# Eight-core decoder layer: fillers beside three turns, two weight sums moved to VectorE, a flip moved ahead, one copy moved to ScalarE

## The chip, the cores and the metric

The kernel runs on all 8 cores of one Trainium2 chip, four to a die. Each core works on one batch element by itself; nothing is exchanged between cores. The metric is the device time of the slowest core in microseconds.

## What is computed

One decoder layer on x (8, 256, 128), one batch element per core, three blocks with a residual each:

```python
x = x + self_attention(layernorm(x))     # 16 heads of 8, causal; plus skip_gain*eye - centre_gain*uniform
x = x + cross(layernorm(x), ctx, ctx)    # q,k,v from a spline ("KAN") layer, rotary embedding, 16 heads
x = x + ffn(layernorm(x))                # silu(gate) * up, down; int32 weights scaled by 1/127

def kan_linear(x, base_w, spline_w, spline_scaler):     # x = concat(q, k, v) = concat(normed x, ctx, ctx)
    base = silu(x2) @ base_w.T
    bases = b_splines(x2, grid)                         # 8 basis functions of each input
    sw = spline_w * spline_scaler[..., None]
    return base + bases.reshape(n, -1) @ sw.reshape(out, -1).T
```

The inputs k and v of the spline layer are the same ctx, so their weights can be added once: for each of the 8 bases, w1 * scaler1 + w2 * scaler2 is formed on the chip, and the product with ctx is then made once.

## The kernel before

The order of work is written out by hand for each engine, and semaphores join the engines. The 256 tokens are two tiles t of 128 rows. The names that matter here:

- **SyncE** issues every load from one queue, in program order (L689 to L711). `spl(r, k)` is a piece of the spline weights, r = 0 for x, 1 and 2 for the two copies of ctx; each piece holds two of the eight bases. Then come `base` (L704), the scaler for x, the pieces for x, and what the later blocks need.
- **GpSimd** prepares the weights. For each of the 8 bases in `PLANE_ORDER` it scales the piece of r = 1 and that of r = 2 (L735) and adds them (L744, which releases one step of `kan_w_ready[1]`). After the fourth basis it waits for `base`, adds two of its parts (L747) and halves them (L749). Then it scales the eight bases for x and halves their base part (`kan_w_ready[0]`), prepares a few output weights, and makes the base inputs silu(ctx) and silu(x) for each tile (`pool_silu`, L538 and L540).
- **TensorE** works through self-attention in units: scores, turns of the probabilities (`pe_turn`, L333), products with the values (L378), turning back (`pe_turn_out`, L397), the flip of the normalised output (`pe_flip`, L411), projection (`project_out`, L975 and L976). Between these stand the spline products of ctx, `kan_qk` for queries and keys (L985, 4 instruction records for a step) and `kan_values` (L996, 2 records for a step). Each step of ctx waits for its step of `kan_w_ready[1]` and for its input plane. Then come the transposes of the second norm (L233), the spline products of x, and the base step `[4]` of ctx and x, which waits for silu.
- **VectorE** and **ScalarE** share the copies of turned units from PSUM to SBUF (`dve_out` L350, `act_out` L356), with the list of those that ScalarE takes given as `(6, 10)` at L617. VectorE also takes row maxima, divisions, norms, residuals (L1177) and spline planes (L571 to L596); ScalarE takes exponentials, squares, clips and the copies of norms.
- `warm_up` issues TensorE products of a block of zeros, `idle_in`, into a bank that is overwritten later.

Of the kernel before, what the change touches and what calls it, by code (L numbers as in the profile page):

```python
# [11 lines left out]
BF16 = mybir.dt.bfloat16  # L12
# [86 lines left out]
def build(nc, a, out):  # L99
    with ExitStack() as ctx:  # L100
# [44 lines left out]

        idle_in = sb("idle_in", [P, 512], BF16)
        exp_table = sb("exp_table", [P, 1])
# [4 lines left out]
        def kan_w(n, c):  # L152
# [5 lines left out]

        ld = {n: sem("ld_" + n) for n in ("x", "first", "qk_w", "masks", "attn", "uniform", "ctx", "scaler", "scaler_x", "base",
                                          "rope", "mask_q", "out", "ffn")}  # L160
# [6 lines left out]
        ctx_v_scaled = sem("ctx_v_scaled")  # L167
        base_summed = sem("base_summed")
        kan_w_ready = [sem(f"kan_w_ready{n}") for n in range(2)]
        out_w_ready = sem("out_w_ready")  # L170
# [3 lines left out]
        def warm_up(pe, n, bank, start=True):  # L174

            for _ in range(n):
                nc.tensor.matmul(bank[:], idle_in[:, 0:P], idle_in[:], start=start, stop=True, skip_group_check=True)  # L177

# [433 lines left out]
        def by_lanes(t):  # L612
# [3 lines left out]
                                 1.0, [*banks[0:3], banks[6]], banks[3:5], banks[5], banks[2], [banks[5], banks[3]], [(banks[5], 0), (banks[5], 0)],  # L616
                                 (6, 10), (x2_added.sem, 1))  # L617
        cross = CrossAttention("cross", by_lanes(0) + by_lanes(1),
# [64 lines left out]
        with nc.Block() as block:  # L683
            @block.sync
            def _(sp):
# [8 lines left out]
                sp.dma_start(ctx_t[:], a["ctx_t"]).then_inc(ld["ctx"], 16)  # L694
                sp.dma_start(scaler[:, 1:3], a["scaler"][:, 1:3]).then_inc(ld["scaler"], 16)
                load_splines(1, 0)
                load_splines(2, 0)
                load_splines(1, 1)
# [19 lines left out]
            def _(pool):  # L718
# [20 lines left out]
                for i, c in enumerate(PLANE_ORDER):  # L739
                    scale(1, c, kan_w(1, c), ctx_scaled)  # L740
                    scale(2, c, spl[:, 2, c], ctx_v_scaled)
                    pool.wait_ge(ctx_scaled, i + 1)
                    pool.wait_ge(ctx_v_scaled, i + 1)
                    nc.gpsimd.tensor_tensor(kan_w(1, c), kan_w(1, c), spl[:, 2, c], ALU.add).then_inc(kan_w_ready[1], 1)  # L744
                    if i == 3:
                        pool.wait_ge(ld["base"], 16)
                        nc.gpsimd.tensor_tensor(base[:, 1], base[:, 1], base[:, 2], ALU.add).then_inc(base_summed, 1)  # L747
                        pool.wait_ge(base_summed, 1)
                        nc.gpsimd.tensor_scalar(kan_w(1, NB), base[:, 1], 0.5, None, ALU.mult).then_inc(kan_w_ready[1], 1)  # L749
# [29 lines left out]
            def _(act):  # L779
# [79 lines left out]
                self_att.act_exp(act, 11)  # L859
                self_att.act_out(act, 10)  # L860
                self_att.act_values(act, 1, 0)
                act.wait_ge(ctx_kan.masked.sem, NB)
# [78 lines left out]
            def _(pe):  # L941
# [31 lines left out]
                def project_out(t):  # L973
                    await_(pe, self_att.flipped_out, t)
                    nc.tensor.matmul(proj_place[t], extra_t[:, t], w_proj, start=True, stop=False)  # L975
                    nc.tensor.matmul(proj_place[t], self_att.o_feat[:, t], w_proj, start=False, stop=True).then_inc(self_proj.sem, 1)  # L976

                def kan_qk(source, w, t, steps, sides=range(2)):

                    for i in steps:  # L980
                        c = STEPS[i]
                        source.pe_wait(pe, t, i)
                        pe.wait_ge(kan_w_ready[w], i + 1)
                        for n in sides:
# [5 lines left out]
                def kan_values(source, w, t, steps):  # L990

                    for i in steps:
                        c = STEPS[i]
                        source.pe_wait(pe, t, i)
                        pe.wait_ge(kan_w_ready[w], i + 1)
                        last = nc.tensor.matmul(kan_v[t], source.planes[t][:, c], kan_w(w, c)[:, 2 * D:3 * D],  # L996
                                                start=(source is ctx_kan and i == t == 0), stop=False, skip_group_check=True)
# [50 lines left out]
                for u in range(3):  # L1048
                    self_att.pe_turn(pe, u)
                self_att.pe_scores(pe, 4, 5, 6, 7)  # L1050
                self_att.pe_turn(pe, 3)
# [23 lines left out]
                kan_qk(ctx_kan, 1, 0, range(5, 7))  # L1075
                self_att.pe_turn_out(pe, 1)
                kan_qk(ctx_kan, 1, 0, range(7, 9))
                self_att.pe_flip(pe, 1)
                kan_values(ctx_kan, 1, 0, range(0, 2))
                project_out(1)  # L1080
                kan_values(ctx_kan, 1, 0, range(2, 4))
                norm2.pe(pe, 0)
# [81 lines left out]
            def _(dve):  # L1164
                def self_q_copies(t):
                    dve.wait_ge(q_projected, t + 1)
                    for l in range(HL - 1 + t):
                        nc.vector.tensor_scalar(self_att.q[:, l, t], q_place[t], bias_q, col(f"scaled_lane{l}"),
                                                ALU.add, ALU.mult).then_inc(q_by_dve, 1)

                def centre():
                    await_(dve, self_att.v_ready, NT - 1)
# [39 lines left out]
                self_att.dve_out(dve, 1)  # L1212
                self_att.dve_out(dve, 2)
                self_att.dve_max(dve, 4)
                self_att.dve_out(dve, 3)
# [18 lines left out]
                ctx_kan.dve_planes(dve, 0, 1)  # L1234
                self_att.dve_out(dve, 11)
                norm2.dve_steps(dve, 0, range(0, 2))
# [133 lines left out]
```

## Time and profile before

| | us |
|---|---|
| median of 3 runs | 108.47 (108.19 to 108.47) |
| profiled execution, device time | 108.2 |
| its span on the slowest core (core 3) | 106.4 |
| spans of the other cores | 104.7 to 106.1 |
| busy on core 3: TensorE, VectorE, ScalarE, GpSimd | 92.4, 79.1, 64.8, 53.9 |

The span runs from the first to the last instruction of a core; the device time is 1.8 us longer than the longest span. All times below are microseconds from a core's span start. Matmuls overlap, so the time from one group's start to the next one's is what a group costs. A line number is that of the kernel before. "Granted clock" 1.00 is 2.4 GHz, 0.50 is 1.2 GHz.

### The profile page before, as it was taken

Reading aid. Unit: us, or ns where it says so; the run is one execution under the profiler, and the core shown is the slowest. Engines: PE = TensorE matmul, PEld = TensorE weight load, DVE = VectorE, ACT = ScalarE, POOL = GpSimd, SP = SyncE. Lnnn points to the kernel's source line nnn. Section 1 sums busy time; section 2 is a strip of 40 time slices with the busy share of each in tenths; the row PEclk is TensorE's granted clock in tenths of the full one; section 3 lists DMA queues with packets and bytes.
Section 4 is the critical chain, followed back from the end, with each engine's and each line's share of the span. In section 5 each row is a group of like instructions: output and inputs, shape, how many; then the busy total and the mean of one; then the engine's idle time right before and its main releaser. Section 6 shows DMA issues by size and latency. Waiting matters only on the chain.

```text
span 106.4 us, 2572 instructions; the slowest of 8 cores (104.7 to 106.4 us)
## 1 busy us (share of the span) xinstructions
PE 92.4 (87%) x873; PEld 71.3 (67%) x873; DVE 79.1 (74%) x286; ACT 64.8 (61%) x180; POOL 53.9 (51%) x74
## 2 busy tenths in 40 slices
PE   5999979689996849999999999998987969888891
PEld 2367537466774649999999797875754738555590
DVE  1938974849989855983998499969489798897641
ACT  5029993798985213949910365978849958471230
POOL 7140599999999999999420059990000110300000
PEclk9999999999999995799999999999999999999999
DMA  2699999999994000000000000000000000000001
GB/s 76 125 267 232 300 283 333 328 316 339 325 294 156 9 3 6 0 0 0 0 6 0 0 3 0 0 6 0 0 6 0 0 3 0 6 0 0 0 0 52
DMA packets 5581, 9.24 MB, mean 87 GB/s; under 512 B 448, under 2 KB 4672, under 8 KB 5568
## 3 DMA queue, kind: packets, MB, share of 16 engines
q1 hardware_dynamic: 5568, 9.08, 29.3%
q8 instruction: 7, 0.11, 0.4%
q14 instruction: 6, 0.05, 0.2%
HBM read 8.95 MB, written 0.13 MB: 85 GB/s over the span
## 4 chain that ended last, share of the span: by engine, by line
PE 35%; POOL 23%; ACT 13%; DVE 10%; DMA 8%; issue 4%; SPq 3%; POOLq 0%; DVEq 0%; ACTq 0%
POOL spl L735 14%; PE bank L985 14%; DMA spl<-in_spline 8%; POOL spl L744 8%; ACT probs L320 6%; PE bank L996 5%; PE bank L298 4%; DVE bank L467 3%; ACT keys L356 3%; PE bank L177 2%; PE bank L1018 2%; PE bank L333 2%; ACT ctx_kan_u L511 1%; PE bank L1027 1%; PE bank L1022 1%
## 5 line engine op out<-in xcount | busy, mean ns | idle before, releaser
L735 POOL TENSOR_TENSOR spl<-spl,scaler 128x384 f32<-128x384 f32 x24 | 23.4, 998 | 4.1 <-DMA spl<-in_spline 4.1
L333 PE MATMUL bank<-first,probs 128*128 128x128 f32 x112 | 18.7, 286 | 2.2 <-ACT keys L356 1.4
L320 ACT ACTIVATE probs<-bank,cross_row_max 128x256 f32<-128x256 f32 x32 | 13.4, 494 | 6.7 <-DVE cross_row_max L467 6.6
L333 PEld LDWEIGHTS bank<-first,probs 128*128 128x128 f32 x112 | 12.4, 140 | 7.3 <-ACT keys L356 2.5
L350 DVE COPY keys<-bank 128x512 f32<-128x512 f32 x18 | 12.3, 687 | 3.8 <-PE bank L333 3.8
L177 PE MATMUL bank<-idle_in 128*128 128x512 bf16 x43 | 14.0, 447 | 1.2 <-DVE idle_in L1203 1.2
L467 DVE CUSTOM_DVE_ANT_0 bank<-bank,mask_q 128x256 f32<-128x256 f32 x32 | 12.5, 458 | 2.1 <-PE bank L298 2.1
L320 ACT ACTIVATE probs<-bank,self_row_max 128x128 f32<-128x128 f32 (+1 forms) x32 | 11.0, 453 | 0.9 <-DVE self_row_max L445 0.9
L985 PE MATMUL bank<-ctx_kan_planes,spl 128*128 128x128 f32 x64 | 9.5, 301 | 2.0 <-POOL spl L744 2.0
L538 POOL TENSOR_TENSOR ctx_kan_planes<-ctx_kan_planes,cross_o_feat 128x128 f32<-128x128 f32 x2 | 0.9, 456 | 19.0 <-ACT ctx_kan_planes L505 19.0
L985 PEld LDWEIGHTS bank<-ctx_kan_planes,spl 128*128 128x128 f32 x64 | 8.7, 214 | 2.5 <-DVE ctx_kan_planes L596 2.1
L445 DVE TENSOR_REDUCE self_row_max<-bank 128x2 f32<-128x512 f32 (+1 forms) x12 | 7.7, 683 | 2.2 <-PE bank L298 2.2
L744 POOL TENSOR_TENSOR spl<-spl 128x384 f32<-128x384 f32 x8 | 8.0, 997 | 1.1
L177 PEld LDWEIGHTS bank<-idle_in 128*128 128x128 bf16 x43 | 4.8, 114 | 5.4 <-issue 3.0
L237 ACT ACTIVATE norm_xt<-bank 128x128 f32<-128x128 f32 x6 | 1.7, 278 | 10.9 <-PE bank L233 10.9
L985 PE MATMUL bank<-x_kan_planes,spl 128*128 128x128 f32 x64 | 8.1, 278 | 0.0
L985 PEld LDWEIGHTS bank<-x_kan_planes,spl 128*128 128x128 f32 x64 | 7.5, 192 | 0.2
L1012 PEld LDWEIGHTS bank<-kan_wo,ctx_kan_planes 128*128 128x128 f32 x36 | 4.9, 191 | 2.5 <-issue 2.3
L767 POOL TENSOR_SCALAR cross_q<-q_roped,first 128x128 f32<-128x128 f32 x4 | 2.3, 604 | 8.4 <-DVE q_roped L1190 8.4
L1012 PE MATMUL bank<-kan_wo,ctx_kan_planes 128*128 128x128 f32 x36 | 5.6, 282 | 0.7 <-DVE ctx_kan_planes L580 0.7
L356 ACT ACTIVATE keys<-bank 128x512 f32<-128x512 f32 x10 | 6.2, 616 | 0.0
L378 PE MATMUL bank<-keys,self_v_aug 128*32 128x128 f32 x96 | 3.9, 277 | 1.8 <-DVE keys L350 1.1
(148 smaller groups left out, 205.5 us busy)
## 6 DMA issues: line engine op xcount, KB each, us to landing
spl<-in_spline SPq DMA_DIRECT2D x12, 384.0 KB, 11.3
out_w<-in_out_w SPq DMA_DIRECT2D x1, 640.0 KB, 12.9
base<-in_base SPq DMA_DIRECT2D x1, 576.0 KB, 13.3
rope_c<-in_rope SPq DMA_DIRECT2D x1, 576.0 KB, 13.3
ffn_i<-in_ffn SPq DMA_DIRECT2D x1, 576.0 KB, 13.7
scaler<-in_scaler SPq DMA_DIRECT2D x1, 384.0 KB, 5.1
uniform<-in_uniform SPq DMA_DIRECT2D x1, 256.0 KB, 10.1
mask_q<-in_mask_q SPq DMA_DIRECT2D x1, 256.0 KB, 11.2
```

What stands on the lines that cost most here:

```text
L177: nc.tensor.matmul(bank[:], idle_in[:, 0:P], idle_in[:], start=start, stop=True, skip_group_check=True)
L320: nc.scalar.activation(probs[u % len(probs)][:, at], self.score_bank(u)[:, at], ACT.Exp, bias=self.row_max[t][:, h:h + 1], scale=self.sign ...
L333: last = nc.tensor.transpose(o[:, c:c + P], probs[u % len(probs)][:, (n * nk + kt) * P:(n * nk + kt + 1) * P], ident)
L350: nc.vector.tensor_copy(dst, src).then_inc(self.out_by_dve, 1)
L356: nc.scalar.activation(dst, src, ACT.Copy).then_inc(self.out_by_act, 1)
L445: nc.vector.tensor_reduce(self.row_max[t][:, h:h + len(ls)], self.score_bank(u)[:].rearrange("p (n k) -> p n k", n=len(ls)), AX.X, ALU.max ...
L467: nc.vector.tensor_tensor_reduce(o[:, n, :], o[:, n, :], mask_q[:, t], -1.0, -LEAST, ALU.add, ALU.min, self.row_max[t][:, h:h + 1]).then_i ...
L735: nc.gpsimd.tensor_tensor(dst, spl[:, r, c], scaler[:, r], ALU.mult).then_inc(done, 1)
L744: nc.gpsimd.tensor_tensor(kan_w(1, c), kan_w(1, c), spl[:, 2, c], ALU.add).then_inc(kan_w_ready[1], 1)
L985: last = nc.tensor.matmul(kan_place[t][n], kan_w(w, c)[:, n * D:(n + 1) * D], source.planes[t][:, c], start=(source is ctx_kan and i == 0 ...
L996: last = nc.tensor.matmul(kan_v[t], source.planes[t][:, c], kan_w(w, c)[:, 2 * D:3 * D], start=(source is ctx_kan and i == t == 0), stop=F ...
L1012: last = nc.tensor.matmul(out_place[t], out_kan.planes[t][:, c], kan_wo[:, c, :], start=(i == 0), stop=(i == KP - 1), skip_group_check=True)
```

## The change

- `idle_in` shrinks from 512 to 128 columns; the filler reads it four times through a broadcast. Two fillers are added behind each of the first three turns.
- The scaler for r = 1 and r = 2 is loaded by two transfers instead of one, the second behind the first piece of splines.
- The sums for the first two bases go from GpSimd (L744) to VectorE, behind `dve_out(2)`. They release a semaphore of their own, which the first two steps of the ctx products wait for; the counts of `kan_w_ready[1]` shift by two.
- The turned unit 11 is copied by ScalarE, behind unit 10, not by VectorE.
- On TensorE the flip and the projection of tile 1, with four `kan_values` steps, stand ahead of `kan_qk(ctx_kan, 1, 0, range(7, 9))`, which waits for the last two weight sums.

```diff
-                nc.tensor.matmul(bank[:], idle_in[:, 0:P], idle_in[:], start=start, stop=True, skip_group_check=True)
+                nc.tensor.matmul(bank[:].rearrange("p (n q) -> p n q", n=4), idle_in[:], idle_in[:].unsqueeze(1).broadcast_to([P, 4, P]), start=start, stop=True, skip_group_check=True)
...
-                                 (6, 10), (x2_added.sem, 1))
+                                 (6, 10, 11), (x2_added.sem, 1))
...
-                sp.dma_start(scaler[:, 1:3], a["scaler"][:, 1:3]).then_inc(ld["scaler"], 16)
+                sp.dma_start(scaler[:, 1], a["scaler"][:, 1]).then_inc(ld["scaler"], 16)
                 load_splines(1, 0)
+                sp.dma_start(scaler[:, 2], a["scaler"][:, 2]).then_inc(ld["scaler_v"], 16)
                 load_splines(2, 0)
...
                     scale(1, c, kan_w(1, c), ctx_scaled)
+                    if i == 0:
+                        pool.wait_ge(ld["scaler_v"], 16)
                     scale(2, c, spl[:, 2, c], ctx_v_scaled)
-                    pool.wait_ge(ctx_scaled, i + 1)
-                    pool.wait_ge(ctx_v_scaled, i + 1)
-                    nc.gpsimd.tensor_tensor(kan_w(1, c), kan_w(1, c), spl[:, 2, c], ALU.add).then_inc(kan_w_ready[1], 1)
+                    if i >= 2:
+                        pool.wait_ge(ctx_scaled, i + 1)
+                        pool.wait_ge(ctx_v_scaled, i + 1)
+                        nc.gpsimd.tensor_tensor(kan_w(1, c), kan_w(1, c), spl[:, 2, c], ALU.add).then_inc(kan_w_ready[1], 1)
...
                 self_att.act_out(act, 10)
+                self_att.act_out(act, 11)
...
+                def weights_wait(w, i):
+                    if w and i < 2:
+                        pe.wait_ge(first_kan_w_ready, i + 1)
+                    else:
+                        pe.wait_ge(kan_w_ready[w], i - 1 if w else i + 1)
...
                     self_att.pe_turn(pe, u)
+                    warm_up(pe, 2, banks[5])
...
+                kan_values(ctx_kan, 1, 0, range(0, 2))
+                self_att.pe_flip(pe, 1)
+                kan_values(ctx_kan, 1, 0, range(2, 4))
+                project_out(1)
                 kan_qk(ctx_kan, 1, 0, range(7, 9))
-                self_att.pe_flip(pe, 1)
-                kan_values(ctx_kan, 1, 0, range(0, 2))
-                project_out(1)
-                kan_values(ctx_kan, 1, 0, range(2, 4))
...
+                def first_sums():
+                    for i, c in enumerate(PLANE_ORDER[:2]):
+                        dve.wait_ge(ctx_scaled, i + 1)
+                        dve.wait_ge(ctx_v_scaled, i + 1)
+                        nc.vector.tensor_tensor(kan_w(1, c), kan_w(1, c), spl[:, 2, c], ALU.add).then_inc(first_kan_w_ready, 1)
...
                 self_att.dve_out(dve, 2)
+                first_sums()
...
-                self_att.dve_out(dve, 11)
```

How the instructions stand on GpSimd, from its first scaling to the sum of `base`, before:

```order
L735 TENSOR_TENSOR spl<-spl,scaler 128x384 x2
L744 TENSOR_TENSOR spl<-spl 128x384
L735 TENSOR_TENSOR spl<-spl,scaler 128x384 x2
L744 TENSOR_TENSOR spl<-spl 128x384
L735 TENSOR_TENSOR spl<-spl,scaler 128x384 x2
L744 TENSOR_TENSOR spl<-spl 128x384
L735 TENSOR_TENSOR spl<-spl,scaler 128x384 x2
L744 TENSOR_TENSOR spl<-spl 128x384
L747 TENSOR_TENSOR base<-base 128x384
```

and now (L737 are the scalings, L749 the sums, L752 the sum of `base`):

```order
L737 TENSOR_TENSOR spl<-spl,scaler 128x384 x6
L749 TENSOR_TENSOR spl<-spl 128x384
L737 TENSOR_TENSOR spl<-spl,scaler 128x384 x2
L749 TENSOR_TENSOR spl<-spl 128x384
L752 TENSOR_TENSOR base<-base 128x384
```

Two of the four sums ahead of `base` are gone; from `base` on, GpSimd's list is the same as before.

On TensorE, from the values of the last group of self-attention to the second norm's first transpose, before:

```order
L378 MATMUL bank<-keys,self_v_aug 32x128 x16
L985 MATMUL bank<-ctx_kan_planes,spl 128x128 x4
L397 MATMUL bank<-first,o_group 128x128 x4
L985 MATMUL bank<-ctx_kan_planes,spl 128x128 x4
L411 MATMUL bank<-first,o_tok 128x128
L996 MATMUL bank<-spl,ctx_kan_planes 128x128 x2
L975 MATMUL bank<-attn_w,extra_t 128x128
L976 MATMUL bank<-attn_w,self_o_feat 128x128
L996 MATMUL bank<-spl,ctx_kan_planes 128x128 x2
L233 MATMUL bank<-first,norm_xn 128x128
```

and now (L997 is `kan_qk`, L1008 `kan_values`, L412 the flip, L981 and L982 the projection):

```order
L379 MATMUL bank<-keys,self_v_aug 32x128 x16
L997 MATMUL bank<-ctx_kan_planes,spl 128x128 x4
L398 MATMUL bank<-first,o_group 128x128 x4
L1008 MATMUL bank<-spl,ctx_kan_planes 128x128 x2
L412 MATMUL bank<-first,o_tok 128x128
L1008 MATMUL bank<-spl,ctx_kan_planes 128x128 x2
L981 MATMUL bank<-attn_w,extra_t 128x128
L982 MATMUL bank<-attn_w,self_o_feat 128x128
L997 MATMUL bank<-ctx_kan_planes,spl 128x128 x4
L234 MATMUL bank<-first,norm_xn 128x128
```

The flip, four steps of `kan_values` and the projection now stand ahead of the two `kan_qk` steps that wait for the last weights; behind the transpose L234 the order is unchanged.

## Rows read from the trace of the kernel before

**Rows 1.** Cores: span, mean granted TensorE clock.

```profile
core 0: 105.8 us, clock 0.984
...
core 3: 106.4 us, clock 0.984
...
core 6: 105.9 us, clock 0.999
core 7: 106.1 us, clock 0.984
```

**Rows 2.** Timeline, core 3, GpSimd: start, length, line, tiles, [idle before].

```profile
24.12 1.00 POOL L747 TENSOR_TENSOR base<-base 128x384 f32<-128x384 f32 x1
...
37.62 0.99 POOL L744 TENSOR_TENSOR spl<-spl 128x384 f32<-128x384 f32 x1
...
49.24 0.46 POOL L540 TENSOR_TENSOR ctx_kan_planes<-ctx_kan_planes,ctx_t 128x128 f32<-128x128 f32 x1
...
51.14 0.46 POOL L540 TENSOR_TENSOR x_kan_planes<-x_kan_planes,norm_xt 128x128 f32<-128x128 f32 x1
```

**Rows 3.** One line's instructions, core 3, the load of base: ns; us to landing.

```profile
L704 SPq DMA_DIRECT2D base<-in_base x1: 959/959/959, 10.6 to 10.6; - x1
...
DMA to landing us min/median/max: 13.3/13.3/13.3
```

**Rows 4.** Timeline, core 6, GpSimd.

```profile
24.06 1.00 POOL L747 TENSOR_TENSOR base<-base 128x384 f32<-128x384 f32 x1 [0.30 <-DMA base<-in_base]
...
51.16 0.46 POOL L540 TENSOR_TENSOR x_kan_planes<-x_kan_planes,norm_xt 128x128 f32<-128x128 f32 x1
```

**Rows 5.** Timeline, core 6, TensorE.

```profile
38.73 0.68 PE L985 MATMUL bank<-ctx_kan_planes,spl 128*128 128x128 f32 x4 [1.61 <-POOL spl L744]
...
40.88 0.27 PE L233 MATMUL bank<-first,norm_xn 128*128 128x128 f32 x1
40.99 1.95 PE L985 MATMUL bank<-ctx_kan_planes,spl 128*128 128x128 f32 x16
...
49.73 0.71 PE L985 MATMUL bank<-ctx_kan_planes,base 128*128 128x128 f32 x4
...
51.67 0.71 PE L985 MATMUL bank<-x_kan_planes,base 128*128 128x128 f32 x4
```

**Rows 6.** Timeline, core 3, TensorE.

```profile
15.80 0.61 PE L432 MATMUL bank<-masks 128*128 128x256 bf16 x4 [0.71 <-ACT probs L320]
...
38.76 0.68 PE L985 MATMUL bank<-ctx_kan_planes,spl 128*128 128x128 f32 x4 [1.95 <-POOL spl L744]
...
52.14 0.61 PE L985 MATMUL bank<-x_kan_planes,base 128*128 128x128 f32 x4
```

**Rows 7.** Timeline, TensorE, the same wait on core 7, then on core 4.

```profile
38.84 1.19 PE L985 MATMUL bank<-ctx_kan_planes,spl 128*128 128x128 f32 x4 [2.35 <-POOL spl L744]
...
38.93 0.68 PE L985 MATMUL bank<-ctx_kan_planes,spl 128*128 128x128 f32 x4 [1.90 <-POOL spl L744]
```

**Rows 8.** Stretches, cores 0, 3, 7, 4: PE, PEld, DVE, ACT, POOL busy, clock, DMA.

```profile
16.09:19.50 3.41, 3.41 (x24) 2.47 (x23) 0.78 (x2) 0.72 (x2) 3.27 (x4) 0.50 1.05 318
...
40.28:43.69 3.41, 3.41 (x19) 3.41 (x18) 2.64 (x12) 1.74 (x6) 3.41 (x5) 0.50 0.02 5
...
38.32:41.73 3.41, 2.89 (x13) 2.92 (x14) 0.00 (x0) 0.86 (x3) 3.41 (x5) 0.50 0.01 2
...
40.00:44.00 4.00, 4.00 (x37) 3.92 (x36) 2.92 (x13) 3.01 (x10) 4.00 (x5) 1.00 0.01 4
```

**Rows 9.** Timeline, core 3, VectorE.

```profile
17.50 0.69 DVE L445 TENSOR_REDUCE self_row_max<-bank 128x2 f32<-128x512 f32 x1 [1.68 <-PE bank L298]
...
40.87 0.29 DVE L1177 TENSOR_TENSOR first<-first,bank 128x128 f32<-128x128 f32 x1 [2.18 <-PE bank L976]
```

**Rows 10.** One line's instructions, VectorE: L1195 on core 3, L220 on core 6; ns min/median/max.

```profile
L1195 DVE TENSOR_TENSOR spl<-spl,bank x1: 555/555/555, 99.8 to 99.8; 128x384 f32<-128x384 f32 x1
...
L220 DVE TENSOR_SCALAR norm_xn<-first,norm_v x6: 341/347/1140, 5.4 to 98.6; 128x128 f32<-128x128 f32 x6
```

More of the change, by code:

```diff
@@ L143, in build @@
         ffn_i = sb("ffn_i", [P, 3, FT * P], I32)
-        idle_in = sb("idle_in", [P, 512], BF16)
+        idle_in = sb("idle_in", [P, P], BF16)
         exp_table = sb("exp_table", [P, 1])
@@ L157, in build @@
         ffn_w = sb("ffn_w", [P, 3, FT * P])
-        ld = {n: sem("ld_" + n) for n in ("x", "first", "qk_w", "masks", "attn", "uniform", "ctx", "scaler", "scaler_x", "base",
+        ld = {n: sem("ld_" + n) for n in ("x", "first", "qk_w", "masks", "attn", "uniform", "ctx", "scaler", "scaler_v", "scaler_x", "base",
                                           "rope", "mask_q", "out", "ffn")}
@@ L168, in build @@
         base_summed = sem("base_summed")
+        first_kan_w_ready = sem("first_kan_w_ready")
         kan_w_ready = [sem(f"kan_w_ready{n}") for n in range(2)]
@@ L982, in kan_qk @@
                         source.pe_wait(pe, t, i)
-                        pe.wait_ge(kan_w_ready[w], i + 1)
+                        weights_wait(w, i)
                         for n in sides:
@@ L994, in kan_values @@
                         source.pe_wait(pe, t, i)
-                        pe.wait_ge(kan_w_ready[w], i + 1)
+                        weights_wait(w, i)
                         last = nc.tensor.matmul(kan_v[t], source.planes[t][:, c], kan_w(w, c)[:, 2 * D:3 * D],
```

## The prediction

> **What bounds the kernel now.** I read the spans first: the slowest core ends at 106.4, and cores 0, 3, 6 and 7 end between 105.8 and 106.4 [rows 1]. Then I read the GpSimd timeline, since it has almost no gap between 12 and 52 us. On core 3 GpSimd starts the sum of `base` at 24.12, its last ctx weight sum at 37.62, silu of ctx tile 0 at 49.24 and silu of x tile 0 at 51.14 [rows 2]. That last one ends at 51.60, so from the start of the `base` sum to the x silu GpSimd needs 27.48 us of work in one piece, none of which the change touches.
>
> TensorE hangs on that piece twice. It waits for the last weight sum (1.95 us on core 3, 1.61 on core 6 [rows 5, 6]), and it waits for silu: on core 6 the x silu ends at 51.16 + 0.46 = 51.62 [rows 4] and TensorE's x base step starts at 51.67 [rows 5]. From that step TensorE is busy up to the cross-attention, and the end follows at a fixed distance: 105.9 - 51.67 = 54.2 on core 6 and 106.4 - 52.14 = 54.3 on core 3 [rows 1, 5, 6]. So a core ends 54.2 us behind its **x base step**, which stands on GpSimd's x silu (core 6), or 0.5 us behind it where TensorE is late (core 3: 52.14 against 51.60).
>
> Core 3 is late because of its clock. Behind its wait of 1.95 us the granted clock is 0.50, the 1.2 GHz level, from 40.28 to 43.69; core 7 waited 2.35 and had 0.50 from 38.32 to 41.73; core 4 waited 1.90 and stayed at 1.00, and so did core 6 (mean clock 0.999) with 1.61 [rows 1, 5 to 8]. Core 0 has its 0.50 earlier, 16.09 to 19.50, in the turns [rows 8].
>
> **The change part by part.** The profiled execution took 108.2 us, 1.8 more than its longest span; it lies at the low end of the three runs (median 108.47). The sum is made against 108.2.
>
> *Two sums leave GpSimd.* A sum takes 0.99 [rows 2], and the wait for its two scalings about 0.1, so GpSimd reaches `base` 2 x 1.09 = 2.2 us earlier: 24.12 - 2.2 = 21.9 on core 3. But `base` isn't there yet. Its load is issued at 10.6 and lands 13.3 later, at 23.9 [rows 3]. Before, that was hidden by 0.2 us; core 6 already waited 0.30 for it, with its sum at 24.06 [rows 4]. GpSimd will now wait about 2 us for this load, and everything behind moves by 24.12 - 23.97 = 0.15 on core 3 and by 0 on core 6. The load can't come earlier, since the same bytes stand ahead of it in the queue. So of 2.2 us about 0.1 arrives.
>
> *Scaler in two transfers.* One more issue on SyncE's queue, the bytes unchanged. The trace has no such split here. If the transfers behind are limited by bytes it costs 0, if one issue slot counts, at most about 0.4 (a load issue of this queue takes no less before the queue backs up; that of `base` takes 0.96 [rows 3]); it may also save nothing, as the second scaling waits for a spline piece in any case. I take 0, since the issues are already backed up at `base`.
>
> *Two sums on VectorE.* Nearest row: a 128x384 add with one operand in PSUM, 0.56 [rows 10]. Two make 1.1, in the 1.68 us in which VectorE waits ahead of the row maximum at 17.50 [rows 9]; cost 0. Queued behind them are that maximum and `dve_out(3)`, for which ScalarE and TensorE wait. What could make it dearer shows on core 6: L220 takes 0.35 by itself and 1.14 once, beside GpSimd [rows 10], 0.8 more. With 0.8 on both, the sums take 2.7 and the maximum starts 1.0 late; self-attention has that much room, as TensorE waits for GpSimd at its end in any case. So 0 to 0 at the end, but TensorE's arrival may move by up to 1 us (below). The Trainium skill ("SBUF — State Buffer", "SBUF: two separate sides") says that a VectorE instruction with two SBUF inputs and a GpSimd one that reads SBUF lock each other out for a whole instruction. The long L220 agrees in kind; by that rule the late case is the likelier, and GpSimd loses about 1 us too, in its new wait for `base`.
>
> *Fillers, small `idle_in`.* Six products in a stage where TensorE waits for ScalarE, 0.71 us ahead of the masks at 15.80 [rows 6]. They keep the clock up where core 0 lost it [rows 8]. Core 0 still reached GpSimd's gate in time (its end, 105.8, is that of the undisturbed cores), so this is worth 0; if a pair were not covered it would delay the next turn by under 0.5, again ahead of GpSimd.
>
> *Unit 11 by ScalarE, flip ahead.* The first takes a copy off VectorE. The second puts four `kan_values` steps, flip and projection into the wait for the last weights: on core 6 the stretch from 38.73 to the norm transpose at 40.88 was 2.15 [rows 5]; now only one step stands between (four records, a quarter of the 1.95 of sixteen in the same rows, 0.49), so the transpose comes 1.7 us earlier. VectorE's 2.18 us ahead of the residual [rows 9] goes too.
>
> **What is late next.** From the transpose to the ctx base step TensorE took 49.73 - 40.88 = 8.85 on core 6 [rows 5], of which some 0.5 were short waits for VectorE. Moved 1.7 earlier it arrives at 47.5 to 48.1. But silu of ctx still ends at 49.7 (core 3: 49.24 + 0.46 [rows 2]), and GpSimd has not moved. So **TensorE now waits 1.6 to 2.2 us for silu**, then does six records of base products (0.7 by the 1.95 for sixteen), and the same twice over with waits of about 0.25, as GpSimd's silus follow 0.95 apart (49.24 and 51.14 with one between [rows 2]). The gap that was closed at 38 us opens again at 48, and its length is of the kind that dropped the clock on cores 3 and 7 and not on cores 4 and 6.
>
> There it is dearer than at 38, since no wait for GpSimd follows. A drop lasts 3.4 us [rows 8] and work in it runs at half speed: it loses up to 1.7. The short waits (0.5) and a drop that begins inside the gap take some back: 0.9 to 1.7 us, and all of it reaches the end. What half clock does to one step shows on core 7, 1.19 against 0.68 on core 4, drain included [rows 7].
>
> **The sum.** Without a drop: core 6 stays at 105.9 and core 3 comes from 106.4 to about 105.75 (x base step at 51.5); time 105.9 + 1.8 = 107.7. With drops: four late cores (0, 3, 6, 7) stand within half a microsecond. By the rows, two of the three cores that waited 1.9 or more dropped and core 6 at 1.61 did not, so I take 0.55 for each; that at least one of four drops is 1 - 0.45^4 = 0.96 if this reading holds. The latest then ends 1.2 us behind 105.9: 107.1 + 1.8 = **108.9**, between 108.3 and 109.4.
>
> **Rivals.**
> 1. *The clock holds* at the silu wait: TensorE arrives later (the sums on VectorE push self-attention by up to 1 us), the gap stays at 1.2 to 1.6 us, as on core 6 before. Then the drops at 40 us are gone and nothing replaces them: 107.7 (107.4 to 108.0). It decides at the length of the silu wait: under 1.6 us no core of [rows 5 to 8] dropped.
> 2. *The `base` load isn't the stop*: it lands earlier as GpSimd's early scalings change what is in flight, and GpSimd gains the whole 2.2 us. Silu and x base step move by as much: about 106, and 107 with a drop. Against it: core 6's 0.30 wait, and 23.9 on core 3.
> 3. *The extra issue delays `base`* by up to 0.4 us on top of the forecast: 109.3, up to 109.8.
> 4. *Nothing changes*, since what was gained at 38 is lost at 48 in equal measure: this is the lower half of the forecast's own spread.
>
> **How the numbers follow.** Forecast 0.65, rival 1 0.20, rival 2 0.08, rival 3 0.07. A measurement of this kernel tells about 0.3% from no change, 0.33 us: 108.14 to 108.80. Of the forecast's 108.3 to 109.4 I put 0.39 above 108.80 and 0.26 within; rival 3 lies above; rival 1 below but for 0.01, rival 2 below. Slower 0.46, same 0.27, faster 0.27. The range leaves out most of rival 2 and the top of rival 3: 107.5 to 109.6; the forecast's own is 108.3 to 109.4.
>
> **What would show it.** On GpSimd: a wait of about 2 us for the load of `base`, its sum at 23.5 to 24.1 on most cores, its last ctx weight sum still near 37.6. On TensorE: no wait over 1 us near 38, a wait for silu of 1.6 to 2.2 near 48, the clock at 0.50 for 3.4 us from about 50 on several cores, x base steps near 52.5 to 53 there and near 51.6 elsewhere. On core 0's kind of place, 16 to 20 us, the clock stays at 1.00. The prediction is wrong if `base` starts near 22, if the clock holds on all late cores, or if the end no longer follows the x base step by 54.2.

## The result and the profile after

The changed kernel takes 108.92 us (median of 20 runs, 108.36 to 109.97), the kernel before 108.56 beside it (20 runs): a ratio of 1.0067, 95% interval 1.004 to 1.0094. It is slower, by 0.7% in the ratio and by 0.3% in the medians; the forecast was 108.9. Ratios and the core readings below leave out executions with one die clearly behind the other or over 1.5% above the fastest of their kernel (8 of these 20 of the kernel before lie that high), and the medians keep them.

The profiled execution took 108.36 us, 1.8 more than its longest span. The cores of the changed kernel, to be read beside [rows 1]:

```profile
core 0: 105.0 us, clock 1.000
...
core 3: 106.3 us, clock 0.984
core 4: 105.9 us, clock 1.000
...
core 7: 106.6 us, clock 0.984
```

Six of eight cores lost some clock; cores 0 and 4 did not, and they are the first two to end. GpSimd, core 0 and then core 7, answers to [rows 2, 4] (L752 is the sum of `base`, L749 the last ctx weight sum, L541 silu):

```profile
23.08 1.00 POOL L752 TENSOR_TENSOR base<-base 128x384 f32<-128x384 f32 x1 [1.53 <-DMA base<-in_base]
...
36.62 1.00 POOL L749 TENSOR_TENSOR spl<-spl 128x384 f32<-128x384 f32 x1
...
48.36 0.50 POOL L541 TENSOR_TENSOR ctx_kan_planes<-ctx_kan_planes,ctx_t 128x128 f32<-128x128 f32 x1
...
50.35 0.46 POOL L541 TENSOR_TENSOR x_kan_planes<-x_kan_planes,norm_xt 128x128 f32<-128x128 f32 x1
```

```profile
23.16 1.00 POOL L752 TENSOR_TENSOR base<-base 128x384 f32<-128x384 f32 x1 [1.49 <-DMA base<-in_base]
...
36.69 1.00 POOL L749 TENSOR_TENSOR spl<-spl 128x384 f32<-128x384 f32 x1
...
48.33 0.58 POOL L541 TENSOR_TENSOR ctx_kan_planes<-ctx_kan_planes,ctx_t 128x128 f32<-128x128 f32 x1
...
50.45 0.46 POOL L541 TENSOR_TENSOR x_kan_planes<-x_kan_planes,norm_xt 128x128 f32<-128x128 f32 x1
```

GpSimd now stands and waits for the load of `base`, as forecast, here for 1.5 us, and both cores run their weights within 0.1 us of each other. Yet core 0 ends at 105.0 and core 7 at 106.6. TensorE tells why; core 0, then core 7, from the ctx base step on (L1016 is the first rotation):

```profile
48.91 0.71 PE L997 MATMUL bank<-ctx_kan_planes,base 128*128 128x128 f32 x4 [2.12 <-POOL ctx_kan_planes L541]
...
50.86 0.71 PE L997 MATMUL bank<-x_kan_planes,base 128*128 128x128 f32 x4
51.41 3.74 PE L997 MATMUL bank<-x_kan_planes,spl 128*128 128x128 f32 x32
54.98 0.61 PE L1016 MATMUL bank<-qk_sin,rope_c 128*128 128x128 f32 x4
```

```profile
48.97 0.71 PE L997 MATMUL bank<-ctx_kan_planes,base 128*128 128x128 f32 x4 [1.57 <-POOL ctx_kan_planes L541]
...
51.03 1.16 PE L997 MATMUL bank<-x_kan_planes,base 128*128 128x128 f32 x4
51.98 4.62 PE L997 MATMUL bank<-x_kan_planes,spl 128*128 128x128 f32 x32
56.43 0.61 PE L1016 MATMUL bank<-qk_sin,rope_c 128*128 128x128 f32 x4
```

Both wait for silu, and then core 7 needs 7.46 us from the first base step to the rotation where core 0 needs 6.07. The granted clock in that stretch (columns as in [rows 8]), cores 0, 4, 7:

```profile
50.00:54.00 4.00, 3.99 (x34) 3.80 (x35) 1.57 (x8) 0.00 (x0) 1.60 (x4) 1.00 0.02 4
...
50.00:54.00 4.00, 3.93 (x31) 3.55 (x32) 1.94 (x7) 0.69 (x2) 2.46 (x6) 1.00 0.00 0
...
50.00:54.00 4.00, 4.00 (x21) 3.98 (x22) 2.05 (x8) 0.69 (x2) 1.70 (x4) 0.57 0.00 0
```

Core 7 gets 21 products through where core 0 gets 34. All eight cores wait for silu (1.57 on core 7, 2.11 to 2.19 on the others). The wait for the last weight sum, 1.61 to 2.35 in [rows 5 to 7], is down to 0 to 0.87; core 4 has the longest:

```profile
38.73 0.68 PE L997 MATMUL bank<-ctx_kan_planes,spl 128*128 128x128 f32 x4 [0.87 <-POOL spl L749]
```

VectorE's two new sums (L1188) on core 4, with the row maximum behind them, and GpSimd's scalings beside them:

```profile
15.22 2.61 DVE L1188 TENSOR_TENSOR spl<-spl 128x384 f32<-128x384 f32 x2
17.75 0.68 DVE L446 TENSOR_REDUCE self_row_max<-bank 128x2 f32<-128x512 f32 x1
```

```profile
L737 POOL TENSOR_TENSOR spl<-spl,scaler x24: 992/1005/1316, 10.6 to 46.4; 128x384 f32<-128x384 f32 x24
```

On this core they take 1.3 us each and fill more than the 1.68 us wait of [rows 9]. The maximum starts at 16.91 to 18.09 over the cores, against 16.82 to 18.34 before (17.50 is core 3).

### The profile page after: what moved, and what is told of

It reads as the page before. It is cut to its first block, busy times and chain, and to the rows that moved or that the text cites. A ratio compares the mean times of both kernels' runs of the same rounds, so it can differ in the third digit from the quotient of the medians.

```text
span 106.6 us, 2586 instructions; the slowest of 8 cores (105.0 to 106.6 us)
## 1 busy us (share of the span) xinstructions
PE 93.8 (88%) x879; PEld 71.9 (67%) x879; DVE 81.5 (76%) x287; ACT 65.6 (62%) x181; POOL 52.6 (49%) x72
## 4 chain that ended last, share of the span: by engine, by line
PE 25%; POOL 24%; ACT 13%; DMA 11%; DVE 10%; SPq 9%; issue 4%; POOLq 0%; DVEq 0%; ACTq 0%
POOL spl L737 14%; DMA base<-in_base 11%; PE bank L997 8%; ACT probs L321 6%; SPq L688 5%; PE bank L299 4%; POOL spl L749 4%; DVE bank L468 3%; ACT keys L357 3%; PE bank L178 2%; PE bank L1030 2%; PE bank L334 2%; ACT ctx_kan_u L512 1%; PE bank L1039 1%; PE bank L1034 1%
## 5 line engine op out<-in xcount | busy, mean ns | idle before, releaser
L737 POOL TENSOR_TENSOR spl<-spl,scaler 128x384 f32<-128x384 f32 x24 | 23.7, 1013 | 3.4 <-DMA spl<-in_spline 3.4
L334 PEld LDWEIGHTS bank<-first,probs 128*128 128x128 f32 x112 | 12.5, 141 | 7.1 <-ACT keys L357 2.5
L178 PE MATMUL bank<-idle_in 128*128 128x512 bf16 x49 | 15.8, 440 | 1.0 <-DVE idle_in L1222 1.0
L351 DVE COPY keys<-bank 128x512 f32<-128x512 f32 x17 | 11.6, 688 | 3.6 <-PE bank L334 3.5
L468 DVE CUSTOM_DVE_ANT_0 bank<-bank,mask_q 128x256 f32<-128x256 f32 x32 | 12.5, 460 | 2.1 <-PE bank L299 2.1
L178 PEld LDWEIGHTS bank<-idle_in 128*128 128x128 bf16 x49 | 5.6, 115 | 5.2 <-issue 3.0
L997 PE MATMUL bank<-x_kan_planes,spl 128*128 128x128 f32 x64 | 8.9, 297 | 0.0
L997 PEld LDWEIGHTS bank<-x_kan_planes,spl 128*128 128x128 f32 x64 | 8.4, 213 | 0.1
L997 PE MATMUL bank<-ctx_kan_planes,spl 128*128 128x128 f32 x64 | 8.3, 278 | 0.0
L997 PEld LDWEIGHTS bank<-ctx_kan_planes,spl 128*128 128x128 f32 x64 | 7.6, 192 | 0.4 <-issue 0.4
L357 ACT ACTIVATE keys<-bank 128x512 f32<-128x512 f32 x11 | 6.8, 616 | 0.2 <-PE bank L334 0.2
L749 POOL TENSOR_TENSOR spl<-spl 128x384 f32<-128x384 f32 x6 | 6.1, 1023 | 0.9
L813 ACT ACTIVATE cross_q<-q_roped,first 128x128 f32<-128x128 f32 x4 | 1.3, 392 | 7.4 <-DVE q_roped L1209 7.4
```

The lines of the kernel that those rows point to most:

```text
L178: nc.tensor.matmul(bank[:].rearrange("p (n q) -> p n q", n=4), idle_in[:], idle_in[:].unsqueeze(1).broadcast_to([P, 4, P]), start=start, s ...
L334: last = nc.tensor.transpose(o[:, c:c + P], probs[u % len(probs)][:, (n * nk + kt) * P:(n * nk + kt + 1) * P], ident)
L351: nc.vector.tensor_copy(dst, src).then_inc(self.out_by_dve, 1)
L357: nc.scalar.activation(dst, src, ACT.Copy).then_inc(self.out_by_act, 1)
L468: nc.vector.tensor_tensor_reduce(o[:, n, :], o[:, n, :], mask_q[:, t], -1.0, -LEAST, ALU.add, ALU.min, self.row_max[t][:, h:h + 1]).then_i ...
L737: nc.gpsimd.tensor_tensor(dst, spl[:, r, c], scaler[:, r], ALU.mult).then_inc(done, 1)
```

## The experiments

All ratios are against the kernel before, run beside.

**Hold the clock** (the changed kernel with fillers in the silu waits).

```diff
+                warm_up(pe, 9, banks[5])
                 kan_qk(ctx_kan, 1, 0, [4])
                 kan_values(ctx_kan, 1, 0, [4])
+                warm_up(pe, 1, banks[5])
                 kan_qk(ctx_kan, 1, 1, [4])
                 kan_values(ctx_kan, 1, 1, [4])
+                warm_up(pe, 1, banks[5])
                 kan_qk(x_kan, 0, 0, range(4, 9))
```

> The changed kernel with nine more fillers ahead of the ctx base step (where TensorE waits 2.1 us for silu) and one in each of the two short waits behind it. If the clock drop in that wait is what costs: no core shows 0.50 near 50, x base steps stand at GpSimd's silu (50.9 to 51.9), spans 105.0 to 106.0, time 107.6 (107.2 to 108.0), faster than the kernel before by 0.6 to 1%. Rival, the loss comes from the work added elsewhere (sums on VectorE, fillers, ScalarE's copy) and not from the clock: the clock holds, but the time stays at 108.9.

Measured 108.23 us, ratio 0.9991 (0.9955 to 1.0026): the loss is gone, but the hoped-for gain isn't there. No core lost its clock. The slowest is now core 4, and its GpSimd and TensorE rows say what is left:

```profile
24.82 1.01 POOL L752 TENSOR_TENSOR base<-base 128x384 f32<-128x384 f32 x1 [2.72 <-DMA base<-in_base]
```

```profile
50.66 0.71 PE L997 MATMUL bank<-ctx_kan_planes,base 128*128 128x128 f32 x4 [0.27 <-POOL ctx_kan_planes L541]
```

The load of `base` landed at 24.7 on cores 4 and 6 and at 22.8 on core 0, in one execution. Cores 4 and 6 are the two that end last (106.7 and 106.6), core 0 is the first (104.7).

**Bring `base` early.** On SyncE its load goes ahead of the last four ctx pieces; all else as in the changed kernel. The second form adds fillers (6, 1 and 1 in the places above), the third gives TensorE its old order, with the flip behind the last ctx products.

```diff
+                sp.dma_start(base[:], a["base"]).then_inc(ld["base"], 16)
                 for k in (2, 3):
                     for part in (1, 2):
                         load_splines(part, k)
-                sp.dma_start(base[:], a["base"]).then_inc(ld["base"], 16)
```

> The changed kernel with the load of base moved ahead of the spline pieces k = 2 and 3 in SyncE's queue. If that load is what pins GpSimd: its base sum starts at 21.3 to 22.2 with no wait, silu of ctx ends near 47.3 and of x near 49.3, TensorE's silu wait shrinks to under 0.5 us, the clock holds, x base steps at 49.5 to 50.2, spans about 104, time 105.9 (105.4 to 106.8). Rival, GpSimd is held by VectorE's sums (they lock each other out), not by the load: the sum of base stays at 23 or later, time 108.5 to 108.9.

> The changed kernel with the load of base issued ahead of the last four ctx pieces, and eight fillers in TensorE's waits for silu (six ahead of the first base step, one ahead of the second and third). With the load early alone one core of eight lost its clock from 49 to 53 us and ended at 105.9 where the others ended at 103.8 to 104.5. Theory (two separate costs, the landing of base and the clock behind the silu wait): base sum at 22.0 to 22.7 without a wait for DMA, clock 1.00 on all cores, spans 103.8 to 104.8, time 106.3 (105.9 to 106.7), ratio to the kernel before 0.976 to 0.985, and 0.5 to 1% under the kernel with the early load alone. Rival (the fillers hold TensorE up, or the drop was rare anyway): time as with the early load alone, 107.1, or above it, with the first base step behind silu's end by over 0.3 us.

> The changed kernel with the load of base issued ahead of the last four ctx pieces and TensorE's order of the kernel before (flip behind the last ctx products). Theory (GpSimd sets the end, and the flip ahead only moves TensorE's wait from 38 us to 48 us): last weight sum at 35.5 to 36.3, wait for it 0.8 to 1.3 us instead of 2.2 to 2.4, then no wait over 0.4 us for silu; if the clock holds, x base step at 49.9 to 50.8 and time 106.3 to 106.9, ratio 0.981 to 0.988, as with the flip ahead. Rival (the flip ahead is worth something by itself once base is early, or the clock drops at 38 on most cores as it did with a late base): x base step 0.7 us or more behind the end of GpSimd's third silu, time 107.4 or more, ratio 0.991 or above.

Measured: early alone 107.11 us, ratio 0.9883 (0.9826 to 0.9941); with fillers 106.78, 0.9849 (0.9812 to 0.9886); with the old order 106.67, 0.9818 (0.9775 to 0.9861). The first missed its 105.9 by 1.2 us: TensorE still waited 1.19 to 1.55 for silu, where under 0.5 was expected, and in three of the six runs a core lost its clock (the two fastest took 106.17 and 106.28). Of its profiled execution, GpSimd on core 0, then the stretch of the clock on cores 0 and 5:

```profile
22.25 0.99 POOL L752 TENSOR_TENSOR base<-base 128x384 f32<-128x384 f32 x1
```

```profile
49.00:53.00 4.00, 3.88 (x33) 3.67 (x33) 2.48 (x10) 0.69 (x2) 1.81 (x5) 1.00 0.02 4
...
49.00:53.00 4.00, 3.94 (x22) 3.75 (x22) 2.03 (x8) 0.69 (x2) 2.15 (x5) 0.62 0.00 0
```

Core 0 ended at 104.3, core 5 at 105.9. Core 5 had waited 1.54 for silu; cores 3 and 6 waited as long (1.55 and 1.54) and kept their clock. With the old order the wait stands at 38 us again, 0 to 1.73 long, and no clock fell in the profile. Core 1 of that kernel, with its last weight sum, the longest wait, and the x base step on GpSimd's heels (silu ends at 50.19):

```profile
37.30 0.68 PE L997 MATMUL bank<-ctx_kan_planes,spl 128*128 128x128 f32 x4 [1.73 <-POOL spl L749]
...
50.24 0.71 PE L997 MATMUL bank<-x_kan_planes,base 128*128 128x128 f32 x4
```

The three intervals overlap, so which form is best stays open; that each beats both kernels does not.

**The early load without the sums on VectorE** (the same move on the kernel before).

> The kernel before with the load of base issued ahead of the last four ctx pieces, and nothing else. Theory (GpSimd reaches the sum of base at 24 us there by its own work, the load is the stop only once two sums have left it): base sum at 23.0 to 24.2 as before, no wait for DMA, last weight sum 36.6 to 37.8, time within 0.3% of the kernel before, ratio 0.997 to 1.001. Rival (what made the early load worth 1.6% on the changed kernel is the order of the transfers by itself): base sum near 22.5, ratio 0.985 to 0.990.

Measured 108.16 us, ratio 0.9967 (0.9933 to 1.0001). `base` landed at 17.7 to 19.2, but its sum started at 23.09 to 24.74 (mean 24.11), without a wait; core 0:

```profile
24.26 1.00 POOL L747 TENSOR_TENSOR base<-base 128x384 f32<-128x384 f32 x1
```

GpSimd's own work is the limit there, and the early load alone is worth no more than the interval.

**The sums alone, by leaving them out** (the changed kernel with both back on GpSimd).

```diff
-                    if i >= 2:
-                        pool.wait_ge(ctx_scaled, i + 1)
...
+                    pool.wait_ge(ctx_scaled, i + 1)
...
-                first_sums()
```

> The changed kernel with the first two weight sums back on GpSimd; fillers, split scaler, copy by ScalarE and the flip ahead stay. Theory (the prediction's: what the sums give is taken by the load of base): base sum at 23.3 to 24.6 without a wait for DMA on most cores, silu wait about 2.1, clock 0.50 behind it on four cores or more, ratio to the kernel before 1.004 to 1.010, as the changed kernel's 1.0067 within 0.4%. Rival (the sums do bring half a microsecond, since base lands as early as 23.1): slower than the changed kernel by 0.4% or more, ratio 1.011 or above.

Measured 109.34 us, ratio 1.006 (1.0026 to 1.0095), beside the changed kernel's 1.0067: the ratios say the sums give nothing that can be seen. The rival isn't dead. The sum of `base` starts at 23.9 to 24.9 here, without a wait, and at 23.1 to 24.1 in the changed kernel; the earliest here is core 2:

```profile
23.90 1.00 POOL L751 TENSOR_TENSOR base<-base 128x384 f32<-128x384 f32 x1
```

The raw medians lie 0.4 us apart, and the cores that kept their clock end at 106.03 here and at 105.30 in the changed kernel (table below). They come from two sets of runs; the kernel before shows 105.51 to 105.61 in that column in every set. Between 0 and 0.6% stays open.

**The order on TensorE, alone and left out.** First the kernel before with the new order only, then the changed kernel with the old one.

```diff
-                kan_qk(ctx_kan, 1, 0, range(7, 9))
+                kan_values(ctx_kan, 1, 0, range(0, 2))
                 self_att.pe_flip(pe, 1)
-                kan_values(ctx_kan, 1, 0, range(0, 2))
+                kan_values(ctx_kan, 1, 0, range(2, 4))
                 project_out(1)
-                kan_values(ctx_kan, 1, 0, range(2, 4))
+                kan_qk(ctx_kan, 1, 0, range(7, 9))
```

> The kernel before with the changed order on TensorE alone (flip, four value steps and projection ahead of the last two query-key steps). If the order alone moves the wait from 38 to 48: a silu wait of 1.6 to 2.1 us, 0.50 near 50 on half of the cores or more, time 108.9 (108.5 to 109.3), as the whole change. Rival, the sums on VectorE or the split transfer cost: this kernel stays at 108.4 or below.

> The changed kernel with TensorE's old order at that one place; sums, split scaler, fillers and ScalarE's copy stay. If the order is what costs: the wait for the last weight sum is back (1 to 2 us near 38), no silu wait over 0.7 us, drops near 40 on some cores, time 108.2 (107.7 to 108.6), as the kernel before or slightly below. Rival, the other parts cost: 108.9.

Measured: alone 109.51 us, ratio 1.0103 (1.0063 to 1.0143); left out 109.03 us, ratio 0.9956 (0.991 to 1.0001). So the order by itself makes the kernel slower. In the profiled execution of the order alone, core 4 ended last (107.6); its wait and its clock:

```profile
50.52 1.22 PE L985 MATMUL bank<-ctx_kan_planes,base 128*128 128x128 f32 x4 [2.10 <-POOL ctx_kan_planes L540]
```

```profile
50.00:54.00 4.00, 3.48 (x16) 3.48 (x17) 2.60 (x9) 0.95 (x4) 3.11 (x7) 0.57 0.00 0
```

It is the only core that fell near 50, where half of them or more were expected. Cores 0, 5 and 6 waited 2.11 to 2.13 there and kept the clock; on cores 0 to 3 and 7 it had fallen at 15 to 20 us, in the turns.

With the order left out, all eight cores waited 2.18 to 2.39 for the last weight sum and all eight lost the clock near 38 to 42. On seven a later wait for GpSimd hides most of it: their x base step stands 0.3 to 0.4 us behind silu. On core 7 the clock stayed low twice as long, 6.8 us, the step stands 1.25 behind silu, and the core ends at 107.5:

```profile
38.00:44.80 6.80, 5.72 (x27) 5.75 (x28) 2.40 (x11) 2.22 (x7) 6.80 (x7) 0.50 0.02 4
```

The ratio of 0.9956 counts five of the twelve executions, 107.26 to 108.34 us. Six others took 109.02 to 109.84, the latest core of each at a mean clock of 0.968, where one drop of 3.4 us gives 0.984; one took 114.23. That the change without the order is faster is therefore not shown. No reading of the changed kernel is as low as 0.968.

**The fillers beside the turns, alone.**

> The kernel before with the smaller block of zeros and the two fillers behind each of the first three turns, and nothing else. Theory (the prediction's: a drop at 15 to 20 us lies ahead of GpSimd's gate and is hidden, so the fillers are worth nothing): clock 1.00 between 14 and 20 us on all cores where two to five cores had 0.50, x base steps near 51 to 52 as before, time within 0.3%, ratio 0.997 to 1.003. Rival (the fillers make TensorE earlier in self-attention, its wait at 38 us longer, and so more cores lose the clock there): drops at 38 to 44 on four cores or more and ratio 1.002 to 1.008.

Measured 108.62 us, ratio 1.0036 (0.9997 to 1.0075), and the rival's picture: 1.00 in the turns on all cores, and the drop at 38 to 44 on six of eight. Core 7's wait, then its clock in the turns and behind the wait:

```profile
38.84 1.14 PE L985 MATMUL bank<-ctx_kan_planes,spl 128*128 128x128 f32 x4 [2.41 <-POOL spl L744]
```

```profile
16.00:20.00 4.00, 3.65 (x50) 2.76 (x42) 3.09 (x5) 1.74 (x6) 3.71 (x5) 1.00 1.05 304
38.00:42.00 4.00, 3.16 (x15) 3.19 (x16) 0.07 (x1) 0.86 (x3) 4.00 (x5) 0.61 0.00 2
```

A core that runs the turns at 1.2 GHz comes late to 38 us and finds its weights nearly ready: in the kernel before, the three cores that fell in the turns waited 0 to 0.47 us there, the five others 1.53 to 2.35. The fillers move the drop to a later place, which is dearer by the table below (106.31 - 105.46 = 0.85 for a lost clock, against 105.85 - 105.61 = 0.24 in the kernel before beside it, or 0.31 with the executions that the table leaves out).

**Fillers in the wait at 38 us, on the kernel before.**

```diff
-                kan_qk(ctx_kan, 1, 0, range(7, 9))
+                kan_qk(ctx_kan, 1, 0, range(7, 8))
+                warm_up(pe, 8, banks[5])
+                kan_qk(ctx_kan, 1, 0, range(8, 9))
```

> The kernel before with eight fillers on TensorE between the two kan_qk steps that wait for the last two weight sums (35 to 39 us), and nothing else. Theory (GpSimd sets the end, and the drop that follows this wait on two of eight cores adds 0.5 us to the slowest): no core at 0.50 between 38 and 44 us, spans of at most 106.0, time 0.2 to 0.6% under the kernel before, ratio 0.994 to 0.998. Rival (a drop here is hidden by the later wait for GpSimd): ratio 0.998 to 1.002. The fillers might end after the last weight sum on cores that wait little here; then the flip moves by the rest, up to 1.2 us, and some of the 8.85 us behind it is still covered.

Measured 108.52 us, ratio 1.0009 (0.9981 to 1.0036): the rival. No core lost its clock at 38 to 44, but cores late from the turns paid for fillers that they didn't need (core 1 came to its x base step at 52.19, 1.4 us behind GpSimd's silu), and the slowest, core 3, was at its GpSimd's pace, with the sum of `base` at 25.16.

**The split scaler, alone on the kernel before and taken back from the third form of the early load.**

```diff
-                sp.dma_start(scaler[:, 1:3], a["scaler"][:, 1:3]).then_inc(ld["scaler"], 16)
+                sp.dma_start(scaler[:, 1], a["scaler"][:, 1]).then_inc(ld["scaler"], 16)
                 load_splines(1, 0)
+                sp.dma_start(scaler[:, 2], a["scaler"][:, 2]).then_inc(ld["scaler_v"], 16)
```

> The kernel before with the scaler of ctx loaded by two transfers, the second behind the first piece of splines, and GpSimd's wait for it behind its first scaling; nothing else. In the runs so far GpSimd's second scaling stands at 11.8 to 13.0 us with one transfer (mean 12.5 over the cores of the kernel before) and at 12.6 to 13.6 (mean 13.1) with two transfers and the sums on GpSimd. Theory (the split puts GpSimd's second scaling, and all that follows it, 0.4 to 0.7 us later, so of the 1 us by which the sum of base moves when two sums leave GpSimd a good half only repays the split): second scaling at 13.0 or later on average, base sum 24.2 to 24.6 on average against 23.8 to 24.1, time 0.2 to 0.6% over the kernel before, ratio 1.002 to 1.006. Rival (the prediction's value: the split costs nothing, the spread of the landings between runs made the difference): second scaling near 12.5, base sum 23.8 to 24.2, ratio 0.998 to 1.002.

> The kernel with the load of base ahead of the last four ctx pieces, two sums on VectorE, fillers beside the turns and the old order on TensorE (106.67 us, ratio 0.9818), now with the scaler of ctx in one transfer again. Theory (the split delays GpSimd's start, which is what sets the end here): base sum 0.4 to 0.7 us earlier, at 21.6 to 21.9 on average against 22.3, spans 103.0 to 104.2, time 106.0 to 106.4, ratio 0.975 to 0.980. Rival (the split costs nothing, or VectorE's two sums then come too late for TensorE's first ctx products): base sum at 22.2 to 22.4 or no change in time, ratio 0.980 to 0.986.

Measured: alone 108.37 us, ratio 1.0015 (0.9982 to 1.0049); taken back, 106.83 us, 0.9868 (0.9839 to 0.9897). My theory fell on the second: the sum of `base` started at 22.36 on average with one transfer and at 22.31 with two. The first, alone, is less clear: its time is the rival's, its second scaling stood at 12.79 on average, between the two forecasts, and its sum of `base` at 24.22, at the border of both. Other kernels with one transfer have the second scaling at 12.5 to 12.9 on average, so what had looked like a price lies within the spread of landings between executions.

No run leaves out the copy of unit 11 by ScalarE alone, and none takes the fillers out of the changed kernel.

**The core readings of all runs.** Each run lists span and mean clock of every core; a core below 0.99 lost its clock for a stretch.

| kernel | clock kept: readings, mean span | clock lost: readings, mean span |
|---|---|---|
| before (beside the first runs with `base` early, the silu wait filled, the order alone and left out) | 65, 105.51 | 135, 105.74 |
| changed | 62, 105.30 | 82, 106.59 |
| changed, fillers in the silu wait | 88, 105.42 | 0 |
| changed, old order (five executions) | 20, 105.06 | 20, 105.56 |
| changed, sums back on GpSimd | 38, 106.03 | 58, 107.12 |
| before, beside the last one | 48, 105.61 | 88, 106.03 |
| before, new order only | 16, 105.51 | 56, 106.13 |
| before, fillers beside the turns | 34, 105.46 | 62, 106.31 |
| before, fillers at 38 us | 44, 105.75 | 44, 106.14 |
| before, `base` early | 36, 105.47 | 52, 105.79 |
| before, beside the last three | 59, 105.61 | 109, 105.85 |
| before, split scaler | 41, 105.67 | 55, 106.10 |
| `base` early | 44, 104.10 | 4, 105.60 |
| `base` early, fillers | 48, 104.41 | 0 |
| `base` early, old order | 44, 104.11 | 4, 105.08 |
| `base` early, old order, one scaler transfer | 42, 104.04 | 6, 104.87 |

## Why the prediction was right, and where it was not

**Right: the wait moves from 38 to 48 us.** Forecast a silu wait of 1.6 to 2.2 and none over 1 us near 38; found 1.57 to 2.19, and at most 0.87.

**Right: the clock falls there on about half the cores, and it reaches the end.** I took 0.55 for a core and 1.2 us for its price. Found 82 of 144 readings, 0.57, and 106.59 - 105.30 = 1.29 us; in all 20 runs the slowest core was one that lost its clock. In the kernel before a lost clock costs 105.74 - 105.51 = 0.23; in its profiled execution all five drops lie ahead of GpSimd's silu, at 15 to 20 or 38 to 44 us. Fillers in the silu wait take the loss back (0.9991), which shows the cause. The order alone makes the kernel before slower too (1.0103), with one core seen to fall at 50. The forecast counted four late cores; core 4, at 105.9 like core 6, was a fifth, which by the same reading makes 0.96 into 0.98.

**Right in kind, not shown in size: of 2.2 us about 0.1 arrives.** GpSimd waits for `base` on seven of eight cores, for 0.61 to 1.53 us, where the step had about 2. It took one landing, 23.9, for all: they lie between 23.0 and 24.0 in this profile. And the relief itself is smaller than 2.2: with the load early, the sum of `base` starts at 24.11 on average with the sums on GpSimd and at 22.40 with them on VectorE, 1.7 apart. What arrives of it stays open, from 0.1 us (the cores that kept their clock end at 105.42 with the silu wait filled, at 105.51 in the kernel before) to 0.7 (106.03 with the sums back on GpSimd, 105.30 in the changed kernel). "The load can't come earlier" is true of the change and not of the kernel: its place in the queue was free, and moving it takes the ratio of the changed kernel from 1.0067 to 0.9883. Rivals 2 and 3 fall by the same load: it lands at 23.4 on average in the changed kernel and at 23.5 in the kernel before, neither 2.2 earlier nor 0.4 later.

**Wrong: the time without a drop, 107.7; and luck: 108.9 for 108.92.** Holding the clock gave 108.23, 0.5 above the step. The step took the spans of one profiled execution, at the low end of its runs, for what the slowest of eight cores does. In the profiled execution with the clock held the landing of `base` spreads by 1.9 us over the cores, and the cores where it lands last end last. The second term, 1.2 us for the drop, fits one core (1.29), but the time grew only from 108.23 to 108.92, by 0.7 (0.8 by the ratios). With every clock held the latest core already stands about 1.0 above the mean, 108.23 - 1.8 = 106.4 against 105.42, so a part of the drop's price was there before. Half a microsecond too little and half a microsecond too much cancel; the mechanism earned the direction, not the second digit.

**Wrong: "under 1.6 us no core dropped".** Core 7 fell after 1.57, core 5 of the early load after 1.54, while cores 0 and 4 kept 1.00 after 2.12 and 2.19. So rival 1's condition is no sharp line. The length still counts: 82 of 144 readings lost the clock in the changed kernel, whose profile shows waits of 1.57 to 2.19, and 4 of 48 with `base` early, whose profile shows 1.19 to 1.55. What else decides stays open.

**Wrong in place: the x base step at 52.5 to 53 and "end = x base step + 54.2".** Core 0 keeps it (50.86 + 54.2 = 105.1). The six cores that lost their clock have the step at 51.03 to 52.01 and end 54.3 to 55.6 behind it, so by the prediction's own sign this step failed. Core 7 is the extreme: its clock falls at 50.4, after its second base step has begun, so the x base step still stands at 51.03 and most of the loss lies in the x base step itself (1.16 for 0.71) and the 32 products after it: 106.6 - 51.03 = 55.6. Such a rule holds only while nothing behind the mark changes speed.

**Right, for a reason too short: fillers worth 0.** Alone they are worth 0 to a small loss (1.0036), but not as the step had it: they move the drop to 38 us. Under the change the order has emptied that wait and hands it on to silu; what the fillers are worth there no run shows.

**The sums on VectorE.** One cost 0.65 to 1.41 us (the bounds were 0.56 to 1.35), about the upper bound on most cores, and GpSimd's scalings went from 1.00 to 1.32 at most. The Trainium skill ("SBUF — State Buffer", "SBUF: two separate sides") has the two engines lock each other out when VectorE reads two operands in SBUF beside a GpSimd instruction that reads SBUF; that both got longer agrees. The row maximum came up to 1.0 us later on a core (16.87 to 17.90 on core 2), what the forecast had left for it, and earlier on others. TensorE still came to silu too early on every core: no cost at the end.

## What to carry to other kernels

An engine that is relieved gains only up to the next thing that it waits for: look up when that lands, and if it is a load, move its place in the queue together with the work, since here the load alone gave 0.3% (0.9933 to 1.0001), the relief alone between 0 and 0.6%, and both together 1.2 to 1.8%. Work moved into a wait moves the wait: ask which wait is next, whether the clock may fall in it, and whether anything behind it hides the loss; a drop of 3.4 us ahead of a gate cost 0.2 us here and behind it 1.3, while one of 6.8 us ahead of the gate was not hidden. Where a sum comes out to the last digit, check its terms by runs of their own. With eight cores the time is the latest core's, so price a term by its spread over cores and runs, not by one row.

## What the runs showed of the hardware that I had not expected

A wait of 2.19 us left the clock at 2.4 GHz on one core and one of 1.57 was followed by 1.2 GHz on another, in the same stretch of the same execution. A drop lasted 3.4 us on most cores and 6.8 on one. The load of `base`, with the same bytes ahead of it in its queue, landed between 22.8 and 24.7 us on the cores of one execution. And keeping the clock up in an early stage raised the number of cores that lost it in a later one: before, three of eight fell in the turns and two at 38 us; with the fillers none fell in the turns and six at 38 us.
